# New orders of work, exponential copies shared per batch, and the second normalisation on VectorE in a gated graph network with masked attention

### Which function is being tuned?

```python
for _ in range(3):                                   # x, h: (32, 256, 256) float32
    a = einsum('nm,bmd->bnd', adj, h)
    av = concatenate([a, a], axis=-1)
    z = sigmoid(av @ w3.T + w3_b + h @ u3.T + u3_b)
    r = sigmoid(av @ w4.T + w4_b + h @ u3.T + u3_b)
    hv = tanh(av @ w5.T + w5_b + (r * h) @ u5.T + u5_b)
    h = (1 - z) * h + z * hv
x = layernorm(x + h)
q, k, v = x @ Wq + bq, x @ Wk + bk, x @ Wv + bv      # 8 heads of 32
scores = einsum('bqhd,bkhd->bhqk', q, k) / sqrt(32) + (1 - adj) * -1e9
out = layernorm(x + einsum('bhqk,bkhd->bqhd', softmax(scores), v) @ Wo + bo)
```

### What was edited?

- The lists of TensorE, ScalarE, VectorE and GpSimd are made anew from measured durations; in the list of the DMA queue the stores of batch 1 come before those of batch 0. The two pairs of batches alternate more in the three steps.
- COPIER is now one string for each batch: the copies of head 7 of batch 2 and of heads 6 and 7 of batch 3 go from ScalarE (A) to VectorE (V).
- All eight normalised outputs (`norm2`) are made on VectorE. Before, those of batches 0, 1 and 2 were made on GpSimd and those of batch 3 on VectorE.
- The weights u5 and wq are no longer scaled in a VectorE pass of their own: ScalarE scales as it rounds, and VectorE scales as it subtracts. w5's sum has a semaphore of its own and stays on VectorE.
- The first adjacency product starts on the rounded part of the matrix before its rest is there. There are two idle products fewer at the start.

The diff, cut (lists by their first and last lines):

```diff
 RING = 4
-COPIER = "AVAVAVAA"
-NORMALISED_ON_GPSIMD = (0, 1, 2)
-
-
-WARMING = 6
+COPIER = ("AVAVAVAA", "AVAVAVAA", "AVAVAVAV", "AVAVAVVV")
+
+
+WARMING = 5
 TENSOR_ORDER = in_order("""
-    xt:0 warm:4 u:000 a:000 al:000 xt:1 a:001 al:001 u:001 ul:000 ul:001 r:000 r:001 rl:000 rl:001 v:000 v:001
-    z:000 z:001 w:000 wl:000 u:100 w:001 wl:001 ul:100 u:101 t:000 ul:101 u:010 t:001 u:011 a:010 al:010
...
-    w:121 wl:121 turn:15 k:20 turn:16 q:20 t:121 turn:17 tri:11 vv:20 mix:11 o:10 score:20 x1:30 o:11
-    ol:10 ol:11 q:30 turn:20 turn:21 k:30 vv:30 turn:22 turn:23 score:30 tri:20 mix:20 turn:30 score:21
-    turn:31 turn:32 turn:33 turn:24 tri:30 turn:25 mix:30 turn:26 score:31 tri:21 turn:27 turn:34 mix:21
-    turn:35 o:20 turn:36 o:21 ol:20 ol:21 turn:37 tri:31 mix:31 o:30 o:31 ol:30 ol:31
+    xt:0 warm:3 u:000 ul:000 xt:1 a:000 al:000 u:001 a:001 ul:001 al:001 r:000 rl:000 r:001 rl:001 z:000 z:001
+    v:000 a:100 u:100 w:000 wl:000 al:100 u:101 v:001 w:001 t:000 wl:001 ul:100 a:101 r:100 a:010 ul:101
+    al:010 t:001 u:010 ul:010 rl:100 r:010 u:011 al:101 a:011 rl:010 v:010 z:010 ul:011 al:011 v:100
...
+    wl:120 turn:13 u:121 al:121 tri:10 mix:10 t:120 score:11 ul:121 r:121 rl:121 v:121 z:121 x1:20 w:121
+    wl:121 turn:14 turn:15 q:20 turn:16 turn:17 t:121 k:20 mix:11 tri:11 o:10 vv:20 x1:30 o:11 score:20
+    ol:10 ol:11 q:30 k:30 vv:30 turn:20 turn:21 turn:22 score:30 turn:23 tri:20 turn:30 mix:20 turn:31
+    score:21 turn:32 turn:33 tri:30 mix:30 score:31 turn:24 turn:25 turn:26 turn:27 turn:34 tri:21
+    mix:21 turn:35 turn:36 o:20 turn:37 o:21 ol:20 ol:21 tri:31 mix:31 o:30 o:31 ol:30 ol:31
 """)
 SCALAR_ORDER = in_order("""
-    x_hi:000 xT_hi:000 hi:u3 hi:adjT x_hi:001 a_hi:000 xT_hi:001 hi:w4 a_hi:001 hi:w3 hi:w5 hi:u5
...
-    exp2:23 copy:22 spread:20 exp:30 exp2:30 exp:31 oT_hi:20 copy:30 exp2:31 exp:32 exp2:32 exp:24
-    exp:33 exp2:33 copy:32 exp2:24 exp:25 exp2:25 exp:26 spread:30 exp2:26 exp:27 exp2:27 oT_hi:30
-    copy:24 copy:26 exp:34 spread:21 exp2:34 copy:27 exp:35 exp2:35 exp:36 exp2:36 oT_hi:21 exp:37
-    exp2:37 copy:34 copy:36 copy:37 spread:31 oT_hi:31
+    x_hi:000 xT_hi:000 hi:u3 hi:adjT x_hi:001 xT_hi:001 a_hi:000 hi:w4 a_hi:001 hi:w3 r_tanh:000
+    r_tanh:001 hi:w5 hi:u5 x_hi:100 x_hi:101 rh_hi:000 xT_hi:100 z_tanh:000 rh_hi:001 xT_hi:101 cand:000
...
+    copy:20 copy:22 exp:30 exp2:30 spread:20 exp:31 exp2:31 exp:32 copy:30 exp2:32 exp:33 exp2:33
+    oT_hi:20 exp:24 copy:32 exp2:24 exp:25 spread:30 exp2:25 exp:26 exp2:26 exp:27 exp2:27 exp:34
+    copy:24 exp2:34 copy:26 exp:35 exp2:35 exp:36 exp2:36 spread:21 exp:37 exp2:37 oT_hi:21 copy:34
+    oT_hi:30 spread:31 oT_hi:31
 """)
 VECTOR_ORDER = in_order("""
-    make:power x_lo:000 xT_lo:000 lo:u3 lo:adjT xT_full:000 x_lo:001 sum:w4 a_lo:000 xT_lo:001 lo:w4
-    a_lo:001 sum:w3 sum:w5 sum:u5 lo:w3 lo:w5 lo:u5 make:bias xT_full:001 x_lo:100 rh:000 x_lo:101
...
-    copy:25 oT:30 rcp:21 oT_lo:30 mask:34 mask2:34 mask:35 mask2:35 mask:36 mask2:36 mask:37 mask2:37
-    oT:21 copy:35 oT_lo:21 rcp:31 y2:20 stats2:20 y2:21 stats2:21 moments2:20 moments2:21 var2:20
-    var2:21 oT:31 oT_lo:31 y2:30 y2:31 stats2:30 stats2:31 moments2:30 moments2:31 var2:30 var2:31
-    norm2:30 norm2:31
+    x_lo:000 make:power lo:u3 xT_lo:000 xT_full:000 lo:adjT x_lo:001 xT_lo:001 sum:w4 a_lo:000 lo:w4
+    sum:w3 make:bias a_lo:001 lo:w3 xT_full:001 sum:w5 lo:w5 rh:000 rh_lo:000 x_lo:100 lo:u5 rh:001
...
+    var2:10 mask:24 mask2:24 rcp:30 mask:25 copy:33 mask2:25 mask:26 var2:11 mask2:26 oT:30 mask:27
+    norm2:10 mask2:27 mask:34 mask2:34 mask:35 rcp:21 copy:25 mask2:35 copy:27 mask:36 oT_lo:20 mask2:36
+    mask:37 mask2:37 norm2:11 copy:35 oT:21 copy:36 rcp:31 oT_lo:21 copy:37 oT_lo:30 y2:20 y2:21 oT:31
+    stats2:20 stats2:21 oT_lo:31 moments2:20 moments2:21 var2:20 var2:21 y2:30 y2:31 stats2:30 stats2:31
+    moments2:30 norm2:20 var2:30 moments2:31 norm2:21 var2:31 norm2:30 norm2:31
 """)
 POOL_ORDER = in_order("""
-    npow:020 x1_bo:00 npow:021 x1_bo:10 fan:00 fan:01 npow2:00 norm2:00 fan:10 npow2:01 norm2:01
-    npow:120 x1_bo:20 fan:11 npow:121 x1_bo:30 npow2:10 norm2:10 fan:20 npow2:11 norm2:11 fan:30 fan:21
-    fan:31 npow2:20 npow2:21 norm2:20 norm2:21 npow2:30 npow2:31
+    npow:020 npow:021 fan:00 x1_bo:00 fan:01 x1_bo:10 npow2:00 fan:10 npow2:01 npow:120 fan:11 npow:121
+    x1_bo:20 fan:20 fan:30 x1_bo:30 npow2:10 fan:21 npow2:11 fan:31 npow2:20 npow2:21 npow2:30 npow2:31
 """)
...
@@ -271,10 +270,19 @@
             def copying(self, slot, h):
-                ours = [k for k in range(HEADS) if COPIER[k] == COPIER[h]]
-                return self.copied[COPIER[h]], slot * len(ours) + ours.index(h) + 1
+                copiers = "".join(COPIER[b] for b in range(BATCHES) if lanes_own(b, self))
+                at = slot * HEADS + h
+                return self.copied[copiers[at]], copiers[:at + 1].count(copiers[at])
+
+            def copied_by(self, on, slot, heads):
+
+                copiers = "".join(COPIER[b] for b in range(BATCHES) if lanes_own(b, self))
+                return [k for k in heads if copiers[slot * HEADS + k] == on]
         lanes = [Lane(p) for p in range(PAIRS)]
+
+        def lanes_own(batch, L):
+            return lanes[LANE_OF_BATCH[batch]] is L
         def lane_of(batch):
...
@@ -314,7 +322,7 @@
         order_of = {name: n for n, (_, name, _) in enumerate(all_weights)}
-        CHANGED = ("w4", "w3", "w5", "u5", "wq")
+        CHANGED = ("w4", "w3")
         SCALED = {"u5": 0.5, "wq": -SCORE_SCALE}
         loaded = {name: sem("loaded_" + name) for _, name, _ in all_weights}
...
@@ -448,10 +461,16 @@
                         pe.wait_ge(L.h_lo_made, one)
                     elif p == 1:
                         pe.wait_ge(xT_copied, b + 1)
-                    adj_s = weight("adjT", s)
-                    for c in range(C):
-                        product(beside[:, c * N:(c + 1) * N], (L.h_hi, L.h_lo), adj_s,
-                                columns(b * C + c), whole, start=(c == 0), stop=False, late=0, part="hi")
+                    pieces = ("hi",)
+                    if (p, s, b) == (0, 0, 0):
+                        pieces = ("top", "under")
+                        pe.wait_ge(hi_ready, order_of["adjT"] + 1)
+                    for part in pieces:
+                        if part != "top":
+                            weight("adjT", s)
+                        for c in range(C):
+                            product(beside[:, c * N:(c + 1) * N], (L.h_hi, L.h_lo), w_s["adjT"], columns(b * C + c),
+                                    whole, start=(c == 0 and part != "under"), stop=False, late=0, part=part)
                 if name == "al":
                     pe.wait_ge(L.h_lo_made, one)
...
@@ -637,9 +656,11 @@
             def prepare(name):
                 if name in CHANGED:
                     act.wait_ge(sum_ready, CHANGED.index(name) + 1)
+                elif name == "w5":
+                    act.wait_ge(w5_summed, 1)
                 else:
                     act.wait_ge(loaded[name], 16)
-                copy(flat(w_s[name][0]), half_of(name, 0), hi_ready)
+                copy(flat(w_s[name][0]), half_of(name, 0), hi_ready, SCALED.get(name, 1.0))
             def tanh(to, bank_of, bias, done, scale=1.0):
...
@@ -753,10 +777,7 @@
                 kept_half = half_of(name, 0)
                 dve.wait_ge(loaded[name], 16)
-                if name in SCALED:
-                    nc.vector.tensor_scalar(kept_half, kept_half, SCALED[name], None,
-                                            ALU.mult).then_inc(sum_ready, 1)
-                elif name == "w3":
+                if name == "w3":
                     nc.vector.tensor_tensor(kept_half, kept_half, half_of(name, 1),
                                             ALU.add).then_inc(pair_summed, 1)
                     dve.wait_ge(pair_summed, 1)
@@ -764,11 +785,14 @@
                                             ALU.subtract).then_inc(sum_ready, 1)
                 else:
                     nc.vector.tensor_tensor(kept_half, kept_half, half_of(name, 1),
-                                            ALU.add).then_inc(sum_ready, 1)
+                                            ALU.add).then_inc(w5_summed if name == "w5" else sum_ready, 1)
             def prepare(name):
                 dve.wait_ge(hi_ready, order_of[name] + 1)
-                rest(flat(w_s[name][1]), half_of(name, 0), flat(w_s[name][0]), lo_ready)
+                if name in SCALED:
+                    rest_scaled(flat(w_s[name][1]), half_of(name, 0), SCALED[name], flat(w_s[name][0]), lo_ready)
+                else:
+                    rest(flat(w_s[name][1]), half_of(name, 0), flat(w_s[name][0]), lo_ready)
             def make(what):
...
```

More of the change, by code:

```diff
@@ L51 @@
[L51 to L55, removed]
@@ new lines @@
+    v:000 a:100 u:100 w:000 wl:000 al:100 u:101 v:001 w:001 t:000 wl:001 ul:100 a:101 r:100 a:010 ul:101
```

(68 more changed lines are left out.)

41 lines of the change are left out of this document (6 added, 35 removed).

### What did one profiled run look like?

How to read it: one execution, slowest core, us unless ns; L and a number is a source line. 1 busy time by engine, 2 the same in 40 slices (tenths; PEclk the granted TensorE clock), 3 DMA queues, 4 the chain that set the end, 5 groups by cost and what they waited for, 6 DMA issues and landing times.

```text
span 190.2 us, 4259 instructions; the slowest of 8 cores (188.5 to 190.2 us)
## 1 busy us (share of the span) xinstructions
PE 176.2 (93%) x1612; PEld 162.9 (86%) x1612; DVE 143.8 (76%) x377; ACT 119.2 (63%) x315; POOL 24.7 (13%) x36
## 2 busy tenths in 40 slices
PE   6799999999999999899999999999999999767970
PEld 6699999999999999899997999999899787444740
DVE  1689977797562598997765966898998899965774
ACT  4447864756551624673865995497499296996930
POOL 1000000000000004220010000007130124300063
PEclk9999999999999999999999999999999999988996
DMA  6995005600000000000000000000000000000003
GB/s 116 249 301 166 0 0 132 177 0 5 0 0 3 0 0 3 0 0 3 0 0 3 2 0 5 0 3 28 28 3 2 0 3 28 16 17 0 2 3 110
DMA packets 4676, 6.70 MB, mean 35 GB/s; under 512 B 560, under 2 KB 3248, under 8 KB 4656
## 3 DMA queue, kind: packets, MB, share of 16 engines
q1 hardware_dynamic: 4656, 6.43, 11.9%
HBM read 5.38 MB, written 1.05 MB: 34 GB/s over the span
## 4 chain that ended last, share of the span: by engine, by line
PE 76%; DVE 10%; ACT 5%; DMA 3%; issue 2%; SPq 1%; POOL 1%; POOLq 0%; DVEq 0%
PE gate_bank L386 57%; PE gate_bank L567 5%; PE gate_bank L592 4%; PE gate_bank L556 3%; DMA x<-x 3%; PE gate_bank L486 3%; PE gate_bank L606 1%; ACT z_tanh L716 1%; DVE rhT L818 1%; DVE z_tanh L919 1%; ACT r_tanh L716 1%; DVE r_tanh L919 1%; DVE w_lo L744 1%; PE gate_bank L576 1%; ACT spare_b L304 1%
## 5 line engine op out<-in xcount | busy, mean ns | idle before, releaser
L386 PE MATMUL gate_bank<-aT_parts,w_hi 128*128 128x256 f32 x288 | 50.0, 284 | 0.2 <-DVE w_lo L744 0.2
L386 PEld LDWEIGHTS gate_bank<-aT_parts,w_hi 128*128 128x128 f32 x288 | 40.1, 188 | 1.3 <-issue 0.8
L386 PE MATMUL gate_bank<-aT_parts,w_lo 128*128 128x256 f32 x144 | 28.5, 279 | 0.0
L386 PEld LDWEIGHTS gate_bank<-aT_parts,w_lo 128*128 128x128 f32 x144 | 22.0, 188 | 0.0
L716 ACT ACTIVATE r_tanh<-r_tanh,stat 128x256 f32<-128x256 f32 x32 | 16.0, 502 | 3.7 <-DVE stat L919 3.5
L386 PE MATMUL gate_bank<-rhT_parts,u_hi 128*128 128x256 f32 x96 | 17.4, 285 | 0.0
L647 ACT ACTIVATE r_tanh<-gate_bank,bias_r 128x256 f32<-128x256 f32 x24 | 9.9, 469 | 10.0 <-PE gate_bank L386 9.3
L716 ACT ACTIVATE z_tanh<-z_tanh,stat 128x256 f32<-128x256 f32 x32 | 15.9, 503 | 0.0
L919 DVE CUSTOM_DVE_ANT_0 r_tanh<-gate_bank,mask 128x256 f32<-128x256 f32 x32 | 12.2, 419 | 2.2 <-PE gate_bank L556 2.2
L386 PEld LDWEIGHTS gate_bank<-rhT_parts,u_hi 128*128 128x128 f32 x96 | 13.7, 189 | 0.1
L988 POOL TENSOR_TENSOR rstd<-var,power 128x2 f32<-128x2 f32 x4 | 3.3, 824 | 77.0 <-DVE var L872 77.0
(11 more groups left out here) (148 smaller groups left out, 462.9 us busy)
## 6 DMA issues: line engine op xcount, KB each, us to landing
x<-x SPq DMA_DIRECT2D x4, 256.0 KB, 7.9
out<-x SPq DMA_DIRECT2D x8, 128.0 KB, 1.9
spare_a<-w4T SPq DMA_DIRECT2D x1, 512.0 KB, 6.8
spare_b<-w3T SPq DMA_DIRECT2D x1, 512.0 KB, 7.8
spare_a<-w5T SPq DMA_DIRECT2D x1, 512.0 KB, 9.7
hT<-xT SPq DMA_DIRECT2D x2, 256.0 KB, 10.1
spare_b<-u3T SPq DMA_DIRECT2D x1, 256.0 KB, 4.1
stage<-adjT SPq DMA_DIRECT2D x1, 256.0 KB, 5.4
```

The source lines that it names most:

```text
L386: last = nc.tensor.matmul(psum, left_at(left[l], c), right_at(right[r], c), start=(start and n == 0), stop=(stop and n == wanted[-1]), ski ...
```

### What were the times without the change?

| What | Value |
|---|---|
| Time, median of 3 runs | 192.51 us (192.28 to 192.75) |
| Profiled execution, its own time | 191.98 us |
| Its span (slowest core, 2) | 190.2 us; the eight cores 188.5 to 190.2 us |
| TensorE busy | 176.2 us, 93% |
| VectorE busy | 143.8 us, 76% |
| ScalarE busy | 119.2 us, 63% |
| GpSimd busy | 24.7 us, 13% |
| Chain that ended last | TensorE 76%, VectorE 10%, ScalarE 5%, DMA 3% |

### Did it help?

Change in run time: -2.8%.

| | Before | After |
|---|---|---|
| Time, median | 192.39 us (191.83 to 192.75, 4 runs) | 186.84 us (186.71 to 187.61, 4 runs) |
| Ratio to before, 95% interval | | 0.9717 (0.9691 to 0.9742) |
| Span of the profiled execution, slowest core | 190.2 us (core 2) | 184.9 us (core 2) |
| Spans of the eight cores | 188.5 to 190.2 us | 184.1 to 184.9 us |

The kernel is 5.45 us faster by the ratio (0.0283 of 192.4 us): three times the 1.8 us forecast, and outside the range, whose low end was 188.9 us. Ratios and comparisons leave out slow executions, which come now and then with any of the kernels: two runs of ten with the old tail (213.6 and 213.8 us), two of ten with the copies alone (195.7 and 196.1 us) and one of 19 of the kernel before (212.6 us).

The account below looks back on a forecast made before the run. TensorE was taken to bound the kernel from about 20 to 150 us. Start 0.4, middle 0.5, 150 to 160 us 0.2, copies 1.2, less 0.4: about 1.8 us of 192.5, so 190.7 us, range 188.9 to 192.6.

Parts of the forecast that it names:

- start: Kernel start, where TensorE starves 0.88 us before the first adjacency product and 0.25 us at 17.4 us: 0.4 us gained.
- middle: From 70 to 90 us, where TensorE starves for 0.51 us: new orders gain 0.5 us.
- the stretch from 150 to 160 us: Here TensorE starves for about 0.6 us; new orders gain 0.2 us.
- the copies: In the tail, three copies of 0.58 us each leave ScalarE for VectorE: 1.2 us gained.
- the outputs: Six normalised outputs move to VectorE; two delay the final batch's last powers, up to 0.8 us, likely 0.4 us net cost.
- New orders can win only the time in which TensorE starves: No product is taken away from 30 to 50 us, so gains lie in TensorE's gaps and the tail.
- its own regime: The tail: from 175 to 180 us ScalarE is busy 5.00 of 5.00 us, TensorE 3.82; waits run through ScalarE.
- the freed fan: GpSimd, rid of normalised outputs, is free for the fan of reciprocals; TensorE waited 0.41 us for one.
- The rival, VectorE too full from 150 to 160 us: Normalised outputs ahead of masks and reciprocals wait for GpSimd's power; tail 1.5 us later, 193.3 us; chance of slower 0.16.

Follow-up runs that it names:

- its second part: Kernel before with batch 3's reciprocals, copies, mix and second scores ahead of batch 2's masks 25 to 27, exponentials 26 and 27, turnings 24 to 26: ratio 1.0008.
- the ending alone: Kernel before with the new order only behind batch 3's second scores, copies and normalised outputs as before: ratio to before 1.0162, 3.1 us slower.

### Why was the forecast too small?

**What caused the result.** The main cause is the new tail as a whole, 3.2 us of the 5.45 us: the new order together with the copies and the normalised outputs that left ScalarE and GpSimd. The rest, 2.2 us, came from the new order ahead of the tail (the tail is what comes behind the last turning of the states on TensorE, about 146 us before and 143 us after). Runs put three steps one upon the other. The new order of the tail alone, with copies and outputs left where they were, gave 1.0 us (ratio to before 0.9947, 0.9921 to 0.9973). With the three copies and the outputs of batches 1 and 2 on VectorE, and the weights prepared as changed, it gave 3.2 us (0.9832, 0.9801 to 0.9863): 2.2 us more. The weights' part of that is small: the last turning of the states began at a median of 146.15 us over the cores in this run and of 146.35 us before. The new order ahead of the tail, with batch 0's outputs on VectorE too, gave the last 2.2 us (0.9717, 0.9691 to 0.9742).

The piece of the change that was worth most when it was taken back is the move of six normalised outputs from GpSimd to VectorE. With only these back on GpSimd in the changed kernel the ratio was 0.9826 (0.9776 to 0.9875) instead of 0.9717: 2.1 us. It came in two places. Ahead of the tail a fan of reciprocals came 1.34 us later behind an output of batch 0, and the last turning of the states began 1.0 us later (143.6 instead of 142.6 us, medians over the cores); this lies in the part of the kernel whose change gave the last 2.2 us. Behind the last product, batch 2's two outputs (2.43 us) stood ahead of the last powers, and from the start of the last TensorE instruction to the end took 7.5 us instead of 6.2 us, again medians. The new tail order alone had these 7.5 us as well, with 6.0 us before, so it lost 1.5 us here and came out 1.0 us ahead in the end. The three parts of the tail thus fit its 3.2 us: 1.0 us of order, some 1.3 us of outputs, some 0.7 to 1.0 us of copies (an estimate, since the last two were taken from the changed kernel and not added singly).

**The terms as given.** The forecast added up start 0.4, middle 0.5, the stretch from 150 to 160 us 0.2 and the copies 1.2 us, less 0.4 us for the outputs. That is 1.9 us, not the 1.8 us it went on with; the difference does not matter to the outcome.

**"New orders can win only the time in which TensorE starves", read from its idle time: the size failed.** The forecast gave 0.9 us to start and middle together, from idle gaps of 0.88, 0.25 and 0.51 us. Behind the old head the changed kernel's tail was 2.2 us slower than behind the new one. A part of the miss is that busy time is not work done. In the 20 us from 70 us the kernel before was busy 19.54 us and ran 167 instructions, the changed one 20.00 us and 174: 0.46 us by busy time, 0.83 us by count at 0.118 us each. The Trainium skill ("Perfetto Trace Analysis", section "Identifying the Most-Contended Engine") says that matmul busy time is a poor measure of how close a kernel comes to its bound, since matmuls are pipelined. By that, the trace agrees. By the same count (medians of the cores) the start up to 30 us gave 1.4 us, for which the forecast had 0.4 us, and the stretch from 70 to 90 us 0.8 us, for which it had 0.5 us; these are estimates, and which change of the start made its part was not run. The 2.2 us hold only with the new tail: with the old tail put behind the new head the kernel was just 0.7 us faster than before (0.9966, 0.9946 to 0.9987), and TensorE waited 1.7 us where the two orders are joined.

**The tail: only the copies were credited, and the order was put at nothing. This step failed.** The forecast named the tail as its own regime and the chain through ScalarE's exponentials and copies, rightly. It then made the gain from the copies' 0.58 us each, 1.2 us in sum, and gave no term to the new order there. In the old order the three copies alone gained nothing (1.0029, 0.9998 to 1.0061); in the new one, taking them back cost 0.7 to 1.0 us. The order alone gave 1.0 us, and it is what made the moved copies and outputs pay. What it moved most is the gap from batch 2's first product with v to batch 3's first: 8.7 us before, 4.9 us after on a core with an undisturbed clock. Before, batch 3's first scores came behind turnings that waited for exponentials of batch 2, and its reciprocals behind eight masks. ScalarE, the engine that later was full, was idle meanwhile: 3.44 us busy of 5.00 from 160 to 165 us, and 5.00 of 5.00 after. But closing this gap is not by itself the gain: a kernel with the new order in that stretch alone had the gap at 4.9 us too and was only 0.7 us faster (0.9965, 0.9929 to 1.0). That ScalarE's full early stretch is the reason for the rest is argued from these rows and not shown by a run. The row that the forecast used, ScalarE 5.00 of 5.00 from 175 to 180 us, showed where the late exponentials ended up, not what had made them late.

**The normalised outputs: the sign was wrong, and this is the largest miss of a single term.** The forecast took 0.4 us off, as two of them stand on VectorE between the last moments and the last powers. They do, but the chain of the changed kernel shows only 0.07 us of them there. Putting the outputs back on GpSimd cost 2.1 us. Two of them then stood between the two pairs of powers for 2.43 us, and VectorE waited 2.0 us for the last power instead of 0.4 us. For the freed fan the forecast had only the 0.41 us that TensorE once waited; on one core it was worth 1.0 us. Read in the old trace the last two outputs were free, as GpSimd was idle 0.69 us behind them: batch 3's variances came 4.2 us behind batch 2's there and 2.05 us in the new order. A changed order takes such slack away.

**The rival, VectorE too full from 150 to 160 us, did not come.** VectorE was busy 9.30 us of 10 there before and 9.20 us after; the outputs of batch 1 fitted in behind masks later on. The 193.3 us that the forecast gave for this case do not follow from its 1.5 us: 190.7 and 1.5 us make 192.2 us.

**What does not come in parts.** The new order in one stretch alone, from batch 3's turned rows to its second scores, brought those scores 2.6 us forward and the kernel only 0.7 us: in the old list behind it a copy waited 1.02 us for TensorE, with reciprocals and masks behind it. The new order behind these scores alone made the kernel 3.1 us slower (1.0162, 1.0097 to 1.0228). Some 1.3 us of that are batch 2's outputs on GpSimd ahead of the last powers (7.3 us from the last TensorE instruction to the end, median, against 6.0 us before), and five of its eight cores lost clock; the rest was not taken apart. The whole tail's order without the moved outputs and copies, at 1.0 us, is not clearly better than the stretch alone, at 0.7 us, as their intervals overlap. With them it gave 3.2 us.

**The clock.** Some of the gap between old and new tails lies in single cores. On core 2 before, the granted clock from 170 to 175 us was 0.72, a mean of its two levels of 2.4 and 1.2 GHz. Core 2 before:

```profile
170.00:175.00 5.00, 4.92 (x53) 2.78 (x51) 2.41 (x9) 3.26 (x11) 0.40 (x1) 0.72 0.00 0
```

It looks almost fully busy, but for the same work: the 16 products of batch 3's first product with v took 1.86 us there, and 1.04 us on core 4 at full clock. In the chain of core 2:

```profile
170.52 1.86 PE gate_bank L592 x16
```

and of core 4:

```profile
170.24 1.04 PE gate_bank L592 x16
```

In the 5 us ahead of it, TensorE of core 2 had been busy 3.15 us. The last product with v began at 181.44 us on core 2 and at 180.18 us on core 4, though the first of batch 2 had begun 0.2 us earlier on core 2: some 1.5 us lost on the core that sets the time. Over all undisturbed runs the slowest core was on average 1.4 us behind the median core before (18 runs), 0.7 us with the change (4 runs) and 0.6 us with the tail's new order alone (9 runs). So this explains perhaps 0.7 us of the 5.45 us, and most of the 1.0 us that the order alone gave: its median core was only 0.3 us faster than before (189.4 and 189.65 us). This is an estimate, as it takes the whole difference for one of clock.

### What carries over to other kernels?

Where engines work down fixed lists, look in the old trace for what stands idle early in a stretch whose engine is full late, and count instructions per stretch beside busy time: the second number shows gains that the first hides. Judge a moved operation in the new order, not the old: what is free in slack before may hold up the end of the chain after, even on an engine that is busy 13% of the time, and what stands on the chain may be worth more there than anything taken off. And change a list to the end of its stage: a piece of a good order inside an old one gave back two thirds of what it won, or cost more than it had to give.

### What did the hardware show besides?

- In the profiled executions, each of the six kernels with the old order in some part of the tail (before; the old tail behind the new head; the copies alone; the new order in one stretch, in its second part, in the ending alone) had one to five cores with a granted clock of 0.66 to 0.96 in some 5 us between 165 and 180 us. None of the five with the whole new tail (after, new tail with the old head, copies back, tail order alone, outputs back) had one in that time. The slowest core stood 0.85 to 2.5 us over the median core in the six, and 0.4 to 0.55 us in the five. On core 4 TensorE was busy 3.17 us of 5.00 from 165 to 170 us before and 4.00 us after. But core 4 kept its full clock with 3.17 us where core 2 with 3.15 us did not, and one core (6) kept it with 2.87 us, so busy time alone does not tell which core loses it.
- The same normalised output takes GpSimd 1.22 us and VectorE 0.41 us, a third. The Trainium skill ("GPSIMD Engine Reference", section "4.1 Engine selection") puts GpSimd at about twice VectorE's time for operations with two inputs and near its rate for those with one. This one has one tensor and two values per row as inputs and is not near VectorE's rate; here the measurement decides, 1.22 against 0.41 us.
- Two powers of one column each took GpSimd 1.08 us, and VectorE's output was released 0.53 us behind the second on the final chain; that tail of about 1.2 us is as long as three outputs on VectorE (0.403 us each).
